# Two row minima of adj taken during the projections, and another order of ScalarE's copies, in a two-layer graph network

### What is the reference?

```python
h = relu(layernorm(x))
query, key, value = h @ Wq.T + bq, h @ Wk.T + bk, h @ Wv.T + bv     # first 2048 rows/cols are in 32 graphs of 64
a = where(mask, query @ key.T * scale, 0.0)          # mask: both points in the same graph
scores = (a + adj + adj) * where(mask, 1.0, -1e6)
x = x + (softmax(scores) * mask) @ value
h = relu(layernorm(x))
...                                                  # XW = mobius_matvec(W, h)
x = x + expmap0(relu(logmap0(weighted_midpoint(adj, XW))))
```

### What was edited?

The minima of the first step alone leave the step: `least_upper` (columns 0 to 2047 of the first upper row) stands between groups 5 and 6 of DVE's projections, and `least_lower` (the first lower row) between groups 6 and 7, each into a column of its own (`first_least`). For that, DVE reads the flag after group 5 and waits there only for the flag; POOL masks the first lower row ahead of staging the first queries and waits for one group's graph numbers. The other steps reduce as before. ACT's order in a group becomes: first queries, high part of h, second queries, deviation, graph numbers, lower keys (before: first queries, high part, deviation, second queries, lower keys, graph numbers).

```diff
-        up_bias = mx[:, HC:HC + 2]
+        up_bias, first_least = mx[:, HC:HC + 2], mx[:, HC + 2:HC + 4]
...
             for g in range(NG):
                 diagonal(g)
-            pool.wait_ge(s_kq, KD * (NG // 2 + 1))
             pool.wait_ge(s_fast, 1)
...
+                pool.wait_ge(s_grow, 1)
+                mask_lower(step_at(0))
+                pool.wait_ge(s_kq, KD * (NG // 2 + 1))
                 stage_pair(step_at(0))
                 pool.wait_ge(s_grow, NG)
-                mask_lower(step_at(0))
                 pool.wait_ge(s_kq, KD * NG)
                 steps(pool, step)
...
                 queries(g, 0)
                 if g < NG - 1:
                     relu_h(g + 1, 1 - par)
+                queries(g, 1)
                 if g < NG - 2:
                     deviation(g + 2)
-                queries(g, 1)
+                act.wait_ge(s_grow_ps, g + 1)
+                act.copy(graph_row[:, g * CH:(g + 1) * CH], bank[2][:, :]).then_inc(s_grow, 1)
                 if g + 1 < NG // 2:
                     keys_lower(g + 1)
-                act.wait_ge(s_grow_ps, g + 1)
-                act.copy(graph_row[:, g * CH:(g + 1) * CH], bank[2][:, :]).then_inc(s_grow, 1)
...
-            for g in range(NG):
+            for g in range(NG - 2):
                 project(g, g % 2)
...
-            dve.wait_ge(s_grow, NG)
+            dve.wait_ge(s_fast, 1)
             flag = dve.value_load(fast[0:1, 0:1], min_val=0, max_val=1)
...
+                def least_upper(s, to):
+                    dve.wait_ge(s_beside, 16 * s.n + 16)
+                    dve.tensor_reduce(to, adjU[:, 0:HALF], AX.X, ALU.min)
+                    return to
+                def least_lower(s, to):
+                    dve.wait_ge(s_adjL[s.par], turns(s))
+                    dve.wait_ge(s_pushed, s.n + 1)
+                    dve.tensor_reduce(to, adjL[:, s.par], AX.X, ALU.min)
+                    return to
                 def maximum_upper(s):
-                    dve.wait_ge(s_beside, 16 * s.n + 16)
-                    dve.tensor_reduce(least[:, :], adjU[:, 0:HALF], AX.X, ALU.min)
+                    lowest = first_least[:, 1:2] if is_step(s, 0) else least_upper(s, least[:, :])
...
-                    dve.tensor_reduce(least[:, :], adjL[:, s.par], AX.X, ALU.min)
-                    maximum(s.par, 0, s_maxL)
+                    lowest = first_least[:, 0:1] if is_step(s, 0) else least_lower(s, least[:, :])
+                    maximum(s.par, 0, s_maxL, lowest)
...
+                least_upper(step_at(0), first_least[:, 1:2])
+                project(NG - 2, (NG - 2) % 2)
+                least_lower(step_at(0), first_least[:, 0:1])
+                project(NG - 1, (NG - 1) % 2)
                 scores_upper(step_at(0))
                 scores_lower(step_at(0))
```

More of the change, by code:

```diff
@@ L655, in _ @@
             with pool.Else():
+                pool.wait_ge(s_kq, KD * NG)
                 def pair(s):
@@ L1748, in scores_lower, with maximum @@
                                              op1=ALU.mult).then_inc(s_qk_used, 1)
-                def maximum(par, slot, done, row=None):
+                def maximum(par, slot, done, lowest, row=None):
                     dve.drain()
-                    dve.scalar_tensor_tensor(out=top[:, :], in0=least[:, :], scalar=FAR, in1=top[:, :],
+                    dve.scalar_tensor_tensor(out=top[:, :], in0=lowest, scalar=FAR, in1=top[:, :],
                                              op0=ALU.mult, op1=ALU.max)
@@ L1766, in maximum_upper @@
                     dve.tensor_scalar(top[:, :], top[:, :], row, None, ALU.add)
-                    maximum(s.par, 1, s_maxU, row)
+                    maximum(s.par, 1, s_maxU, lowest, row)
                 def maximum_lower(s):
@@ L1855, in _ @@
             with dve.Else():
+                project(NG - 2, (NG - 2) % 2)
+                project(NG - 1, (NG - 1) % 2)
+                dve.wait_ge(s_grow, NG)
                 def pair(s):
```

### Where does the old version spend its time?

The page is one execution under the profiler, slowest core; times in us unless marked ns, Lnnn a source line. Parts: engine busy times, 40 slices in busy tenths (PEclk is TensorE's granted clock), DMA queues, the critical chain, the costliest instruction groups (busy, mean ns, idle before and its releaser), DMA issues.

```text
span 780.2 us, 14662 instructions
## 1 busy us (share of the span) xinstructions
PE 724.4 (93%) x4920; PEld 671.6 (86%) x4920; DVE 632.8 (81%) x1237; ACT 474.9 (61%) x870; POOL 120.9 (15%) x244
## 2 busy tenths in 40 slices
PE   5999699999999999999779899999999999999980
PEld 4988487888888888778779899999999999999980
DVE  6884677887778788879698888888888888888874
ACT  2553467777777799777554645555554455555853
POOL 3232211112221111285000000000000000000080
PEclk9999899999999999999899999999999999999995
DMA  4244686777677767777909699999899998988541
GB/s 143 80 135 183 224 312 250 291 288 261 245 256 277 289 252 277 277 190 157 214 19 221 142 213 202 202 194 188 188 190 208 200 192 184 191 191 186 122 162 59
DMA packets 52855, 157.11 MB, mean 201 GB/s; under 512 B 8640, under 2 KB 30272, under 8 KB 46656
## 3 DMA queue, kind: packets, MB, share of 16 engines
q1 hardware_dynamic: 52800, 156.47, 73.6%
HBM read 148.03 MB, written 8.42 MB: 201 GB/s over the span
## 4 chain that ended last, share of the span: by engine, by line
PE 42%; issue 29%; DVE 10%; POOLq 5%; DMA 5%; ACT 3%; DVEq 2%; POOL 1%; SPq 1%; ACTq 0%
PE bank L721 41%; DMA adjL<-in_adj 3%; DVE adjT_lo L1562 3%; DMA x_scratch<-x 1%; DVE turned L1554 1%; POOLq L622 1%; DVE bank L1554 1%; POOLq L642 1%; ACT adjT_hi L1066 1%; POOLq L628 1%; DMA w_raw<-in_L_gnn_Wk 1%; POOLq L572 1%; DVE X_lo L1542 1%; PE bank L713 1%; POOL q_low L580 1%
## 5 line engine op out<-in xcount | busy, mean ns | idle before, releaser
L721 PE MATMUL bank<-X_hi,adjT_hi 128*128 128x258 f32 x1024 | 292.5, 286 | 14.4 <-DVE adjT_lo L1562 14.4
L721 PE MATMUL bank<-X_lo,adjT_hi 128*128 128x258 f32 x1024 | 291.9, 285 | 0.0
L721 PE MATMUL bank<-X_hi,adjT_lo 128*128 128x258 f32 x1024 | 291.3, 284 | 0.0
L721 PEld LDWEIGHTS bank<-X_hi,adjT_hi 128*128 128x128 f32 x1024 | 195.6, 191 | 16.5 <-DVE adjT_lo L1562 14.1
L721 PEld LDWEIGHTS bank<-X_lo,adjT_hi 128*128 128x128 f32 x1024 | 195.9, 191 | 0.0
L721 PEld LDWEIGHTS bank<-X_hi,adjT_lo 128*128 128x128 f32 x1024 | 195.8, 191 | 0.0
L870 PE MATMUL bank<-values,probT 128*128 128x256 f32 x512 | 120.8, 380 | 1.4 <-ACT probT L1190 1.4
L1066 ACT CAST adjT_hi<-turned 128x1024 fp32r<-128x1024 f32 x64 | 67.0, 1048 | 69.5 <-PE bank L721 60.6
L870 PEld LDWEIGHTS bank<-values,probT 128*128 128x128 f32 x512 | 92.9, 189 | 14.8 <-ACT probT L1190 2.7
L1066 ACT CAST adjT_hi<-bank 128x1024 fp32r<-128x1024 f32 x64 | 64.9, 1014 | 63.9 <-PE bank L721 49.4
L1562 DVE TENSOR_TENSOR adjT_lo<-turned,adjT_hi 128x1024 fp32r<-128x1024 f32 x64 | 77.7, 1214 | 14.8 <-ACT adjT_hi L1066 14.8
(11 more groups left out here) (226 smaller groups left out, 1087.4 us busy)
## 6 DMA issues: line engine op xcount, KB each, us to landing
adjL<-in_adj SPq DMA_DIRECT2D x120, 512.0 KB, 8.5
adjU<-in_adj SPq DMA_DIRECT2D x32, 1024.0 KB, 7.7
adjL<-in_adj SPq DMA_DIRECT2D x16, 2048.0 KB, 7.8
x_scratch<-x SPq DMA_DIRECT2D x16, 258.0 KB, 3.2
xin<-in_x SPq DMA_DIRECT2D x8, 512.0 KB, 4.1
xt<-in_x SPq DMA_DIRECT2D x16, 256.0 KB, 6.4
adj<-in_adj SPq DMA_DIRECT2D x8, 512.0 KB, 13.4
x_all<-x_scratch SPq DMA_DIRECT2D x16, 256.0 KB, 10.8
```

The costliest lines, as they stand in the source:

```text
L721: last = pe.matmul(dst, a[i][a_cols], b[j][b_cols], start=(k_first and n == 0), stop=(k_last and n == 2))
```

### How fast was the old version?

| | |
|---|---|
| median of three runs | 778.23 us (777.74 to 779.25) |
| profiled execution | 782.14 us |
| its span on the core | 780.2 us |
| PE busy | 724.4 us (93%) |
| DVE busy | 632.8 us (81%) |
| ACT busy | 474.9 us (61%) |
| POOL busy | 120.9 us (15%) |
| granted clock of PE, mean | 0.972 |

### What happened to the run time?

The kernel now needs 0.81% less time.

The changed kernel takes **772.52 us** (median of five runs, 769.54 to 774.48) where the kernel before took 778.23 in the same comparison (777.74 to 779.76): ratio 0.9919, with a 95% interval of 0.9892 to 0.9946. That is 5.7 us less, inside the forecast range and 0.5 from the forecast.

What follows compares the result with a forecast made beforehand. PE was taken to set the pace: gapless projections but for one 0.9 us wait, and a 5.33 us first-step gap at half clock. 1.0 - 0.5 + 5.7 = 6.2 us off 778.23 gives 772.0, range 770.0 to 776.0.

Steps and rivals of the forecast that it cites:

- ScalarE's order: Projections, group 2: graph numbers copied earlier, so PE's wait near 40 us goes; 1.0 us gained.
- The two minima inside the projections: End of projections: the lower minimum waits for the pushed-out block and delays the first scores; 0.5 us lost.
- the landing at 68.05: First lower row of adj, before GpSimd's mask: forecast to land at 68.05, 1.0 earlier than the traced 69.05.
- The stated bound of nothing: Moved minima's loss: nothing, if the first lower row counts as landed when its bulk is in.
- The other end of the bounds: Moved minima's loss: 1.6 us, if the first lower row lands at 69.05 in spite of PE's 1.0.
- The first step: First step without minima: PE's third chunk 3.9 us earlier, plus 1.8 from no half clock; 5.7 us gained.
- The forecast wait of 2.8 us for the window: First step: VectorE waits 2.8 us for the window of adj that the second step's first scores need.
- the next lower row would be issued some 3.5 us earlier: First step's consequence: the next lower row's load is issued 3.5 us earlier, queued behind the window, not ahead.
- the clock did not fall: Rival, first step: the clock falls anyway in PE's two shorter gaps; price 1.8 us, 773.8; chance 0.10.
- The window was not late: Rival, first step: the window takes 9.0 us from issue, so only 0.5 is gained, 777.7; chance 0.09.
- ScalarE's order gave its 1.0: Rival, projections: the order gives nothing, another queue being late at 40; 5.2 gained, 773.0; chance 0.06.
- the late row: Rival, slower: first lower row of adj lands late, one for one past 68.05, up to 787.9; chance 0.05.

Runs made afterwards that it cites:

- e1: The kernel before with only ScalarE's new order of copies, both minima left in the first step; 0.5 us under the kernel before, ratio 0.9992.
- e2: The changed kernel with ScalarE's old order, so only the two minima are moved; 6.8 us under the kernel before, ratio 0.9920.
- e5: The changed kernel with the upper minimum back in the first step, only the lower one moved; 3.7 us under the kernel before, ratio 0.9947.
- e7: The changed kernel with the second step's window of adj loaded in two halves, the first earlier; 6.2 us under the kernel before, ratio 0.9918.
- e8: e7 with the first step's lower exponential put after ACT's first two copies of turned scores; 3.8 us under the kernel before, ratio 0.9958.
- e9: e8 with the third step's window load issued ahead of the next lower row's load; 8.2 us under the kernel before, ratio 0.9906.
- e4: The changed kernel with the first lower row of adj loaded only once PE has turned the last group; 3.7 us under the kernel before, ratio 0.9953.
- e6: The changed kernel with the lower minimum back in the first step, only the upper one moved; 3.5 us under the kernel before, ratio 0.9947.

### Why was the prediction right, point by point?

**ScalarE's order, 1.0.** Right. 1.07 in group 2 of the two profiles, 1.0 between the executions of equal clock. Its time alone (e1) could not have shown it: the runs of one kernel spread over more than that.

**The two minima inside the projections, -0.5.** Right as a mechanism, and mis-sized for this execution, where the term was 0. What was off is the landing at 68.05: it took the 15.9 us of the earlier trace rows as fixed, and the load took 13.5. The stated bound of nothing, for a row that counts as landed when its bulk is in, is not what made it 0: GpSimd began 3 us behind the bulk. The landing moves from execution to execution. In the ten profiles in which the load is issued at its usual place it took 13.0 to 15.9 us; what moves it is open. Of the executions with the lower minimum in the projections, the changed kernel, e2, e5 and e7 (13.0 to 14.2) lose nothing: the second step's first scores come 8.14 to 8.15 us behind PE's first scores. In e8 and e9, at 15.8 and 15.7, DVE waits 1.95 and 1.83 us for the pushed-out block, and they come at 8.65 and 8.53: 0.5 and 0.4 lost, as forecast for 15.9. The other end of the bounds, one for one when later still, is what e4 showed. The upper minimum was free, as forecast.

**The first step, 5.7.** Right: 5.60, in the two parts that were worked out. From PE's first scores to DVE's reading of the second step's scores it was 89.84 - 74.19 = 15.65 and is 81.21 - 69.33 = 11.88, 3.8 less (forecast 3.9), and PE's third chunk follows by the same 0.75; the other 1.8 is the half clock that no longer comes (forecast 1.8). The forecast wait of 2.8 us for the window is there at 2.80, with a transfer of 5.0 us, and ACT is done just in time, as e7 shows from the other side: bring the window earlier, and ACT ends last.

**What was forecast as kept, is kept.** 6.0 us at the last step's load, against 5.6 in the first step. One consequence, that the next lower row would be issued some 3.5 us earlier, was counted as harmless; e8 and e9 show that it is more than that. The window of the third step stands behind that row in SyncE's queue, so the gain holds only because the lower exponential moved up as well.

**The rivals.** In the changed kernel's profile the clock did not fall: gaps of 1.94 and 1.45, and 1.00 throughout. That was not sure: in e2 it fell behind the same gap of 1.94. The price of 1.8 that was put on it holds for neither case: it was next to nothing in e2 and 2.8 in e6 (the last section says why). The window was not late (5.0 again), ScalarE's order gave its 1.0, and the late row needed e4 to happen.

**The sum.** 6.2 forecast, 5.7 by the medians, with an interval from 4.2 to 8.4 that can't tell it from the 6.6 of the two steps in the traces (1.0 + 5.6). What the medians lack is within the spread of the runs, of which the clock at the start of the projections, the landing of the lower row and the stretch behind the last load are three sources. With such an interval, that the forecast came within 0.5 us of the median is luck; that it lies inside the interval is not.

### What carries over to other kernels?

Work that stands alone in a pipeline's first step (here 6.7 us of reductions with nothing to run beside) can be free a stage earlier, if the engine has gaps there and its data has landed; price it by the gaps that are left, and treat the landing as a number that varies by a few microseconds between executions. Before moving an operation, ask which load its buffer's release lets out, and what stands behind that load in the queue: in e8 an exponential that ended 3.8 us later kept PE waiting for 2.7, through a load of another buffer. Where a change is smaller than the spread of the times, compare stretches between the same markers in executions that started at the same clock.

### What did the runs show of the hardware that was not expected?

The same instructions start at different clocks. The stretch from 14 to 26 us has a granted clock of 1.00 in three of the eleven profiles (changed, e4, e8), 0.86 in seven, and 0.72 in that of before, with PE at half clock for a part of its first projection matmuls. At the new order the projections take 53.5 to 53.6 us at 1.00 and 55.1 at 0.86, e4 aside; so 1.5 us of an execution are settled by this alone. The Trainium skill, "TensorE: Matmul & The Clock Gate", Part 1, says that the monitor's window runs freely and does not restart with a kernel; these starts agree with that.

Gaps of 1.94 and 1.45 us, with 3 us of matmuls between them, left the clock at 1.00 in the changed kernel, and one of 3.03 us brought it to 0.50 in e6. But in e2 the fall followed the gap of 1.94 alone, with the same instructions around it. Seven other profiles have a gap of 1.94 or 1.95 at that place and stay at 1.00 behind it (changed and e4 to e9). So these runs give no length of a gap that is safe.

Nor does the length of the gap give the price. In e6 the mean of 0.63 between 84 and 85 and of 0.95 between 91 and 92 put the low clock at about 84.3 to 91.1; in the kernel before, 0.91 between 87 and 88 and 0.68 between 94 and 95 put it at 87.8 to 94.6. The two stretches are equally long, but in e6 PE came back 0.6 us after the fall and worked through the rest of it at half speed (2.8 us lost), while in the kernel before it was idle for the first 2.8 us (1.8 lost): the shorter gap was the dearer one. In e2 the low clock lay at about 81.2 to 84.6, and PE worked in it, but on scores whose successors had to wait for the window anyway. So the price of such a fall is how much of the low stretch PE has work in, less what PE would have waited there at full clock. These are the rows of the kernel before:

```profile
87.00:88.00 1.00, 0.00 (x0) 0.00 (x0) 1.00 (x1) 1.00 (x1) 0.00 (x0) 0.91 0.53 90
...
94.00:95.00 1.00, 1.00 (x4) 0.76 (x4) 0.41 (x2) 0.00 (x1) 0.00 (x0) 0.68 0.17 33
```
